# A branch of VectorE with its two paths swapped, the second stage in both, and a new order of the set-up

**Profiler page.** One profiled execution on the slowest core, in us unless ns is written; L12 is line 12 of the kernel. 1 busy time (PEld: TensorE's weight loads), 2 busy tenths in 40 slices (PEclk: granted clock), 3 DMA queues, 4 the chain that ended last, 5 costly groups with the idle time before them and its releaser, 6 DMA issues.

```text
span 619.6 us, 17248 instructions
## 1 busy us (share of the span) xinstructions
PE 577.9 (93%) x5760; PEld 410.9 (66%) x5761; DVE 435.5 (70%) x745; ACT 401.3 (65%) x703; POOL 443.4 (72%) x550
## 2 busy tenths in 40 slices
PE   7796999999898998489999999999999999999996
PEld 5232333322432332179999999999999999999995
DVE  5475788877588887347777777777777777777774
ACT  4798999888676777146555556655555665555553
POOL 1848999999998100228888888888888888888880
PEclk9998999999999999879999999999999999999999
DMA  6696989999978997766788778877788777777753
GB/s 186 204 309 193 307 290 322 290 306 287 295 235 279 312 314 226 233 239 190 216 210 220 213 222 226 226 220 207 220 210 216 227 225 207 225 217 215 214 124 138
DMA packets 63387, 145.83 MB, mean 235 GB/s; under 512 B 9323, under 2 KB 30582, under 8 KB 63350
## 3 DMA queue, kind: packets, MB, share of 16 engines
q1 hardware_dynamic: 62806, 145.10, 78.9%
q10 hardware_dynamic: 544, 0.27, 0.2%
HBM read 75.93 MB, written 67.27 MB: 231 GB/s over the span
## 4 chain that ended last, share of the span: by engine, by line
PE 66%; DMA 13%; SPq 10%; issue 4%; ACT 3%; DVE 3%; DVEq 0%; ACTq 0%
PE psum L1198 20%; PE psum L1175 11%; PE psum L1207 10%; PE psum L1150 9%; DMA x_scratch<-xt 9%; PE psum L1104 6%; PE psum L1092 4%; DMA xt<-in_x_dram 4%; PE psum L1180 3%; SPq L318 3%; SPq L333 2%; PE psum L1157 2%; SPq L313 2%; DVE xt L918 2%; ACT hid L735 1%
## 5 line engine op out<-in xcount | busy, mean ns | idle before, releaser
L1198 PE MATMUL psum<-toep,xs 128*128 128x256 f16 (+1 forms) x1536 | 158.6, 246 | 0.0
L735 ACT ACTIVATE hid<-psum,bias_all 128x1024 f32<-128x1024 f32 x128 | 135.4, 1108 | 31.6 <-PE psum L1094 31.5
L787 ACT ACTIVATE state<-psum 128x128 f16<-128x128 f32 x192 | 53.2, 277 | 144.0 <-PE psum L1175 128.8
L1198 PEld LDWEIGHTS psum<-toep,xs 128*128 128x128 f16 x1536 | 131.7, 98 | 10.3
L1104 PE MATMUL psum<-hid,w_sb 128*64 128x512 f32 x512 | 125.0, 606 | 8.4 <-DVE xt L918 4.1
L976 DVE SCALAR_TENSOR_TENSOR xs<-psum,xs 128x512 f16<-128x512 f32 x128 | 88.5, 692 | 53.8 <-ACT xs L776 53.8
L918 DVE SCALAR_TENSOR_TENSOR xt<-psum,b_col,xt 128x1024 f32<-128x1024 f32 x64 | 82.1, 1283 | 57.7 <-PE psum L1104 57.7
L485 POOL TENSOR_TENSOR gen<-far_u,near_c 128x512 f32 (+2 forms) x66 | 69.0, 1046 | 60.2 <-issue 55.3
L1092 PE MATMUL psum<-xs,w_tab 64*128 64x512 f16 x384 | 95.6, 383 | 14.2 <-ACT hid L735 10.2
L1175 PE MATMUL psum<-xs,in_tab 128*128 128x128 f16 x1152 | 96.1, 220 | 1.0 <-DVE xs L976 0.7
L1094 PE MATMUL psum<-xs,w_second 64*128 64x512 f16 x384 | 95.7, 383 | 0.0
(11 more groups left out here) (155 smaller groups left out, 768.5 us busy)
## 6 DMA issues: line engine op xcount, KB each, us to landing
xt<-in_x_dram SPq DMA_DIRECT2D x64, 512.0 KB, 5.1
x_scratch<-xt SPq DMA_DIRECT2D x128, 256.0 KB, 4.0
out_dram<-xt SPq DMA_DIRECT2D x64, 512.0 KB, 3.0
xt<-x_scratch SPq DMA_DIRECT2D x62, 512.0 KB, 5.0
toep<-k_halves SPq DMA_DIRECT2D x64, 128.0 KB, 5.8
w_second<-w_tab SPq DMA_DIRECT2D x64, 32.0 KB, 4.6
xt<-x_scratch SPq DMA_DIRECT2D x2, 448.0 KB
ws_raw<-in_L_cond_W_sess_dram ACTq DMA_DIRECT2D x1, 256.0 KB, 4.0
```

Source lines behind the costliest of these rows:

```text
L735: nc.scalar.activation(hid[:, s % 2, j, :], flat(hid_banks(s, j)), ACT.Gelu, bias=bias_all[:, bass.ds(2 * p + j, 1)], scale=UNSCALE).then_ ...
L1198: M(y[:, 0:CHUNK - b * P], u_halves[u][:, s % 2, PER * c + b, :], toep[:, s % NT, half, b * P:CHUNK], start=c % 2 == 0 and b == 0 and n == ...
```

**Old kernel.**

| | us |
|---|---|
| median of 3 runs | 625.95 (623.8 to 626.89) |
| the profiled execution, its own time | 621.43 |
| its span in the trace | 619.6 |
| TensorE busy | 577.9 (93%) |
| VectorE busy | 435.5 (70%) |
| ScalarE busy | 401.3 (65%) |
| GpSimd busy | 443.4 (72%) |
| DMA, mean over the span | 235 GB/s |

**Computes.**

```python
xm = x * cmask[:, :, None]
W = W_sess[session_ids]; b = b_sess[session_ids]
h = gelu(einsum('bct,bch->bht', xm, W) + b[:, :, None])
out = einsum('bht,hs->bst', h, W2) + b2[None, :, None]
x = x + out * tmask[:, None, :]          # t < seq_lens[b]
...
P = dtA[:, :, None] * arange(length)
K = 2.0 * einsum('hn,hnl->hl', Ct, exp(P)).real
y = causal_conv(x, K) + x * D[:, None]   # by FFT in the reference
x = x + y * mask[:, None, :]             # t < length[b]
```

**Modification.** VectorE's branch has the path without masks first and the path with masks second, and each path has its own copy of stage 2 behind it. The low half of the weight table is made before the channel scales. The parameters are spread before the first split, and TensorE turns them before pair 0 rather than behind it; 16 idle products follow there, and 32 elsewhere are gone. SyncE's first transfers have a new order, with the lengths of the convolution last.

```diff
@@ SyncE @@
             load_x(1, 1)
-            sp.dma_start(len_i[:], conv_lens...).then_inc(s_lens, 16)
+            sp.wait_ge(s_offset, 1)
+            at = offsets(0, NX)
+            load_x(2, 2)
             sp.dma_start(w2_sb[:], W2).then_inc(s_small, 16)
+            sp.wait_ge(s_wsplit, 1)
+            load_w(0, at[0])
             for j in range(2):
                 sp.dma_start(b2_col[...], b2...).then_inc(s_small, 16)
+            load_w(1, at[1])
             sp.dma_start(d_col[:], D...).then_inc(s_small, 16)
-            load_x(2, 2)
-            sp.wait_ge(s_offset, 1)
-            at = offsets(0, NX)
-            sp.wait_ge(s_wsplit, 1)
-            for s in range(3):
-                load_w(s, at[s])
+            load_w(2, at[2])
             for s in range(3, NX):
                 load_x(s, s)
                 load_w(s, at[s])
+            sp.dma_start(len_i[:], conv_lens...).then_inc(s_lens, 16)
@@ VectorE @@
+            dve.wait_ge(s_whi, 1)
+            V.scalar_tensor_tensor(out=w_tab[:, :, 1, :], ...).then_inc(s_wsplit, 1)
             dve.wait_ge(s_idsmm, 1)
...
             V.tensor_scalar(onehot[:], ...).then_inc(s_onehot, 1)
-            dve.wait_ge(s_whi, 1)
-            V.scalar_tensor_tensor(out=w_tab[:, :, 1, :], ...).then_inc(s_wsplit, 1)
...
-            split_lo(0, 0)
-            dve.wait_ge(s_biasmm, 1)
-            V.tensor_copy(bias_all[:], psum[:, 7, 0:B]).then_inc(s_bias, 1)
-            split_lo(0, 1)
-            prepare()
+            spread_parameters()
+            split_lo(0, 0)
+            dve.wait_ge(s_biasmm, 1)
+            V.tensor_copy(bias_all[:], psum[:, 7, 0:B]).then_inc(s_bias, 1)
+            take_parameters()
+            find_shortest()
+            split_lo(0, 1)
+            V.tensor_scalar(is_bottom[:], ...)
+            V.tensor_scalar(is_top[:], ...)
             dve.wait_ge(s_small, 64)
             shortest = dve.value_load(seq_min_i[0:1, 0:1])
             before = chain[0]
-            with dve.If(shortest < T):
-                stage1(True)
+            with dve.If(shortest >= T):
+                stage1(False)
+                stage2()
             chain[0] = before
             with dve.Else():
-                stage1(False)
-            ...the second stage of VectorE, once...
+                stage1(True)
+                stage2()
@@ TensorE @@
             M(psum[:, 7, 0:B], bs_sb[:], onehot[:], ...).then_inc(s_biasmm, 1)
-            keep_busy(32)
...
                     hidden(i, s, first, at)
-                    if first and s == 0:
-                        turn_parameters()
...
+            turn_parameters()
+            keep_busy(16)
             pe.wait_ge(s_offset, 1)
             pe.wait_ge(s_wsplit, 1)
             step(0, True, False)
```

More of the change, by code:

```diff
@@ L402, in _ @@
             load_x(1, 1)
-            sp.dma_start(len_i[:], conv_lens.rearrange("(b a) -> b a", a=1)).then_inc(s_lens, 16)
+            sp.wait_ge(s_offset, 1)
+            at = offsets(0, NX)
+            load_x(2, 2)
             sp.dma_start(w2_sb[:], W2).then_inc(s_small, 16)
+            sp.wait_ge(s_wsplit, 1)
+            load_w(0, at[0])
             for j in range(2):
                 sp.dma_start(b2_col[j * H:(j + 1) * H, :], b2.rearrange("(s a) -> s a", a=1)).then_inc(s_small, 16)
+            load_w(1, at[1])
             sp.dma_start(d_col[:], D.rearrange("(s a) -> s a", a=1)).then_inc(s_small, 16)
-            load_x(2, 2)
-            sp.wait_ge(s_offset, 1)
-            at = offsets(0, NX)
-            sp.wait_ge(s_wsplit, 1)
-            for s in range(3):
-                load_w(s, at[s])
+            load_w(2, at[2])
             for s in range(3, NX):
@@ L416, in _ @@
                 load_w(s, at[s])
+            sp.dma_start(len_i[:], conv_lens.rearrange("(b a) -> b a", a=1)).then_inc(s_lens, 16)
             stage1_step(0, True, False)
@@ L848, in _ @@
                             ALU.mult).then_inc(s_offset, 1)
+            dve.wait_ge(s_whi, 1)
+            V.scalar_tensor_tensor(out=w_tab[:, :, 1, :], in0=ws_raw[:], scalar=SCALE, in1=w_tab[:, :, 0, :],
+                                   op0=ALU.mult, op1=ALU.subtract).then_inc(s_wsplit, 1)
             dve.wait_ge(s_idsmm, 1)
@@ L859, in _, with spread_parameters @@
             V.tensor_scalar(onehot[:], sid_all[0:S, :], part_index[0:S, 0:1], None, ALU.is_equal).then_inc(s_onehot, 1)
-            dve.wait_ge(s_whi, 1)
[L862 to L868, removed]
+            def spread_parameters():
                 dve.wait_ge(s_par, 64)
@@ L873, in prepare, with take_parameters, find_shortest @@
                 ins.then_inc(s_par2, 1)
+            def take_parameters():
+                dve.wait_ge(s_parT, 1)
+                V.tensor_copy(parT[:], psum[:, 6, 0:4 * H].rearrange("p (k h) -> p k h", k=4)).then_inc(s_parC, 1)
+            def find_shortest():
                 link(V.tensor_reduce(seq_min[:, 0:1], ids_f[:, 2, :], AX_X, ALU.min))
                 link(V.tensor_copy(seq_min_i[:], seq_min[:, 0:1]))
[L876 to L879, removed]
             def reciprocals():
@@ L950, in stage1 @@
                 step(STEPS - 1, True, masked)
-            split_lo(0, 0)
-            dve.wait_ge(s_biasmm, 1)
-            V.tensor_copy(bias_all[:], psum[:, 7, 0:B]).then_inc(s_bias, 1)
-            split_lo(0, 1)
-            prepare()
-            dve.wait_ge(s_small, 64)
-            shortest = dve.value_load(seq_min_i[0:1, 0:1])
-            before = chain[0]
-            with dve.If(shortest < T):
-                stage1(True)
-            chain[0] = before
-            with dve.Else():
-                stage1(False)
-            dve.wait_ge(x1_ready, PAIRS)
-            V.tensor_scalar(mask, iota_t[:], len_f[:, 0:1], None, ALU.is_lt).then_inc(mask_ready, 1)
-            dve.wait_ge(mask_ready, 1)
             def split_u(i, s, q):
@@ L1029, in step2, with stage2 @@
                         split_out(i + over, slot)
[L1031 to L1040, removed]
+            def stage2():
+                dve.wait_ge(s_lens, 16)
+                link(V.tensor_copy(len_f[:], len_i[:]))
+                dve.wait_ge(x1_ready, PAIRS)
+                V.tensor_scalar(mask, iota_t[:], len_f[:, 0:1], None, ALU.is_lt).then_inc(mask_ready, 1)
+                dve.wait_ge(mask_ready, 1)
+                split_in(0, 0)
+                split_out(0, 0)
+                split_u(0, 0, 0)
+                split_u(0, 0, 1)
+                step2(0, True, False)
+                with dve.Fori(1, CSTEPS - 1) as i:
+                    step2(i, False, False)
+                step2(CSTEPS - 1, False, True)
+                for half in (1, 0):
+                    finish(H - 1, NX - 1, half)
+            spread_parameters()
[5 more added lines that the diff above has]
+            split_lo(0, 1)
+            V.tensor_scalar(is_bottom[:], part_index[:], float(N), None, ALU.is_ge)
+            V.tensor_scalar(is_top[:], part_index[:], float(N), None, ALU.is_lt)
+            dve.wait_ge(s_small, 64)
+            shortest = dve.value_load(seq_min_i[0:1, 0:1])
+            before = chain[0]
+            with dve.If(shortest >= T):
+                stage1(False)
+                stage2()
+            chain[0] = before
+            with dve.Else():
+                stage1(True)
+                stage2()
         @block.tensor
```

**Outcome.** The kernel now needs 0.55% less time.

The changed kernel takes 622.25 us (median of 20 runs, 620.16 to 626.21) against 625.99 us (20 runs, 622.62 to 630.3). The ratio is 0.9945, interval 0.9927 to 0.9964: 3.4 us shorter, between 2.3 and 4.6 us. The ratio goes by runs in the fast state alone and isn't exactly the quotient of the two medians (0.9940); where a kernel is said here to be so many us shorter, that is worked out from its ratio.

What follows compares the result with a forecast made beforehand. The prediction took VectorE to decide how soon the pipeline fills and TensorE to nearly bound the stage after that; 625.95 us less 5 at the start plus 1 at the end gave about 621.9 us, range 618.6 to 625.2.

Steps and rivals of the forecast that it cites:

- the gain of 5 us at the start: Filling of the pipeline of pairs: TensorE goes on about 5 us earlier at pair 2, taken as 5 us off the time.
- the loss of 1 us at the end: VectorE's end: a jump of 4 to 5 us past the path not taken shows by 1 to 2 us, 1 counted.
- That the idle time is the branch: VectorE's 5.87 us idle before its next split: a register read and a taken branch past the masked path.
- TensorE's first output would end at about 17.8 us: Start: pair 2 waits only for TensorE's output 0, ending at about 17.8 us, instead of the split of 21.20.
- The 1 us counted for the earlier weights: Set-up: low half of the weights, and so the first weight load, comes about 1 us sooner.
- That the start is carried through stage 1: Stage 1, close to bound by TensorE: a pipeline shifted as a whole keeps the gain, taken as 5 us.
- The rival, in which transfers swallow the start: First stage: transfers pace it, and a 5.87 us end jump shows 2.8 us, giving 628.8 us; chance of slower 0.06.

**Why the prediction was right, and where its terms were off.**

The forecast was 621.9 us with a range of 618.6 to 625.2 us, faster by over 0.5% as the likeliest case, as 5 us gained at the start less 1 us at the end. The kernel took 622.25 us, 3.4 us less than before (2.3 to 4.6). The mechanism was right. That the number came so close is partly luck: the gain of 5 us at the start was put too high and the loss of 1 us at the end wasn't there, and the two errors took each other away in part.

**The main cause.** In the kernel before, VectorE reached its branch at 15.3 us, jumped past the whole masked path, and made the low half of pair 2 only at 21.20 us (22.30 in a second profile of the same kernel); TensorE had ended its first output at 19.3 (21.2) us and stood until then. In the changed kernel the half is made at 13.46 us, and TensorE doesn't wait. That this wait is the gain is shown by a kernel that keeps the whole change and adds 8 us of idle VectorE work in its place: 626.56 us against 627.36, ratio 0.9993 (0.9969 to 1.0018), all of the gain gone. With 5 more idle operations, 6.7 us, the kernel took 633.64 us, 7.1 us more.

**That the idle time is the branch: right.** It was 5.87 us and 6.56 us in two profiles of the kernel before. With only the two paths swapped it was 0.27 us, with the whole change 0.31 us. The Trainium skill, "Advanced Engine Details and Errata", section "Control Flow Timing", gives about 108 ns for a compare-and-branch. The jump here took far longer than that instruction's price; the measurement decides. Nearer to it are the 0.15 to 0.64 us in which the branch fell through in five profiles, the read of the register included.

**That 5 us are gained at the start: mis-sized.** The step that failed is that TensorE's first output would end at about 17.8 us once VectorE is out of its way. It ended at 21.36 us. The 1 us counted for the earlier weights isn't there, since pair 0 didn't begin sooner: the load of its second weights was issued 2.2 us earlier, at 7.22 us, but TensorE began at 12.16 us (11.72 before). Its 16 idle products ran until 11.96 us, and the load released it 0.2 us later, so with an earlier load alone it could have begun 0.2 us sooner at most. And the products of pair 1 took 0.63 us, not the 0.38 of the first profile. So the second addition, from which on the pipeline is full, moved from 26.07 or 27.18 us to 24.81 us, 1.3 to 2.4 us in the traces. Executions with pair 1 at like speed give 2.4 us both times: with products of 0.60 to 0.63 us 27.18 against 24.81 us, with products of 0.38 us 26.07 against 23.66 us (the changed kernel with the turn of the parameters back behind pair 0). The term was 5 us and measured about half of that. That the first profile of before had the fast products was an accident of that execution: a second one of the same kernel had 0.60 us and ended its output at 21.2 us.

**The parts of the change don't add.** The forecast has one term for the branch, the earlier turn and the earlier weights, and doesn't say that either half might do alone. Swapping the paths alone gave a ratio of 0.9954, all the rest without the swap gave 0.9953, both gave 0.9945. Either takes away the same wait, since pair 2 starts at the later of two things, VectorE's split and TensorE's first output: with the reorder alone the jump still cost 4.17 us of idle VectorE, but it began 2.6 us sooner and the split at 16.93 us was in time for an output that ended at 21.3 us.

**That the start is carried through stage 1: right in the main.** In the two traces the lead was 1.26 us at the second addition, 1.28 us at the twenty-eighth and 1.46 us at the fifty-sixth; then it was lost to one wait, and the last additions are 0.04 us apart. The timed runs, 3.4 us shorter, say that this loss isn't the rule. The rival, in which transfers swallow the start, fell with the two delays: 6.7 us more of idle operations made 7.1 us (4 to 10). That isn't clean evidence for one to one, since the longer delay also slowed TensorE's clock: the second addition moved by 10.4 us.

**That 1 us comes back at the end: wrong.** The last operation of VectorE ends 3.1 us ahead of the end of the span in both kernels, and 3.2 us with the swap alone. The forecast gave the jump past the path not taken the length of the one at the start, 4 to 5 us or more. But the jump isn't of one length. The DMA engines bring in two packets of instructions with each jump. At the start the first of them started 2.0 to 4.6 us after the last operation; at the end it started 0.2 to 0.5 us after it, in all five kernels that have their jump there. With the 1.8 to 2.2 us that passed at the start between that packet and the next operation, the jump at the end is an estimated 2.0 to 2.7 us, and hides in the 3.1.

**What stays open.** The traces show 1.3 to 2.4 us at the start, the times 2.3 to 4.6 us; the ranges only just meet. The kernel with 6 idle operations had its second addition only 0.8 us later than the changed one, in an execution whose branch was also reached 0.8 us sooner, and was 3 us slower by its ratio. So that the late split takes the gain back is shown by the times; how 1 to 2 us at the start become 3 us isn't. Single profiles are a poor measure here: from the first addition to the end of the span two profiles of the same kernel took 597.2 and 600.7 us, and all eight profiles 597.2 to 603.6 us. The granted clock may have a part in it. The mean of 35 later executions of the kernel before is 0.9815 (0.9818 in 17 more), that of the 20 of the changed one 0.9835, and among those 35 an execution with 0.001 less took about 0.56 us more; by this estimate some 1.1 us of the gain go with the clock, whether as a cause or because less waiting left a busier TensorE isn't shown. It can't be the whole: the kernel with 6 idle operations had 0.9835 too and kept none of the gain. Whether a late start also makes the later waits of stage 1 a little more frequent wasn't tried. That the set-up of TensorE makes its products fast or slow isn't shown either: the kernel with the turn behind pair 0 had 0.38 us in pair 1, but so had the one with 11 idle operations, whose TensorE set-up is that of the changed kernel with its 0.63. No kernel without idle products ahead of pair 0 was run.

**What to carry to other kernels.**

Where an engine's program has two long paths, put the one that will be taken first, so that the branch falls through, and look at where the taken jump ends against what the next engine is waiting for: only the later of the two counts, and moving the branch ahead in time can do as much as getting rid of the jump. Don't price one jump by another: here the same kind of jump took 4.2 to 6.6 us among the first loads and an estimated 2.0 to 2.7 us at the quiet end. What was gained or lost in filling the pipeline reached the end for the most part, in a stage in which TensorE was 39.3 of 40 us busy. Before a term of a forecast is read from one profile, ask whether a second execution of the same kernel would show it; if the first profile's own time lies at the edge of the timed runs or outside them, it may not.

**What the runs showed of the hardware.**

A taken branch of VectorE over some 270 operations (counted in the program) cost 4.17, 5.87 and 6.56 us from the last operation before it to the first behind it, one that falls through 0.15 to 0.64 us. Each taken jump goes with two packets of 8 KB on a DMA queue of kind "instruction". From the last operation to the first packet passed 2.0, 4.0 and 4.6 us while the DMA engines were 0.91, 0.85 and 0.98 busy with inputs, and 0.2 to 0.5 us at the end of five kernels (0.10 busy in the changed one). From that packet to the next operation passed 1.8 to 2.2 us in the three at the start. That the fetch waits behind the inputs is likely by these numbers but wasn't isolated.

TensorE's products of 512 columns, side by side in two row halves, started 0.42 us apart in the first pairs and 0.22 us apart later, the lower and the upper of its two levels (1.2 and 2.4 GHz). In seven of the eight profiles the window from 8 to 24 us had a granted clock of 1.00 over both, so that column alone doesn't show the stretch at the lower level at the start; the distance of the products does. By the Trainium skill, "TensorE: Matmul & The Clock Gate", section "What's actually happening", the point at which the clock rises differs from run to run of one kernel; the traces agree: pair 1 ran at the lower level in five of the eight profiles and at the upper one in three, and the kernel before is among both.
